# A routed feed-forward kernel: order of the split products, and transposes joined with gate logits

**Trace summary.** One profiled execution on the slowest core, in us unless ns is written; L12 is line 12 of the kernel. 1 busy time (PEld: TensorE's weight loads), 2 busy tenths in 40 slices (PEclk: granted clock), 3 DMA queues, 4 the chain that ended last, 5 costly groups with the idle time before them and its releaser, 6 DMA issues.

```text
span 650.9 us, 11145 instructions
## 1 busy us (share of the span) xinstructions
PE 601.0 (92%) x3284; PEld 496.3 (76%) x3284; DVE 478.6 (74%) x1081; ACT 509.4 (78%) x982; POOL 394.6 (61%) x404
## 2 busy tenths in 40 slices
PE   8889999999999999998999999997899969999992
PEld 7578887877888878877788788875788857777872
DVE  6997865699877997698868996594575935576672
ACT  4898787887888889787888888784797847878871
POOL 5665577444875478446844487677555565577154
PEclk9999999999999999999999999999899978999997
DMA  8310044747966797768967697777766777699940
GB/s 227 101 46 21 7 120 123 253 164 274 350 222 225 280 337 256 240 253 315 330 198 264 239 341 251 247 274 276 273 209 207 279 291 282 186 271 315 344 173 32
DMA packets 74009, 148.01 MB, mean 227 GB/s; under 512 B 8743, under 2 KB 42718, under 8 KB 69470
## 3 DMA queue, kind: packets, MB, share of 16 engines
q1 hardware_dynamic: 66116, 135.17, 59.2%
q0 software_dynamic: 7360, 11.87, 6.5%
q10 hardware_dynamic: 474, 0.28, 0.2%
HBM read 37.42 MB, written 13.14 MB: 78 GB/s over the span
## 4 chain that ended last, share of the span: by engine, by line
PE 60%; DVE 21%; issue 7%; ACT 3%; DMA 3%; POOL 3%; SPq 2%; another core or an unknown queue 1%; DVEq 0%; POOLq 0%; ACTq 0%
PE y L1607 10%; PE z L1587 9%; PE z L1593 9%; PE y L1609 9%; PE y L1608 9%; PE z L1590 8%; DVE h_lo L1406 7%; PE spare L1509 4%; DVE weighted L1326 3%; PE misc L1531 2%; POOL out_dram L896 2%; DVE ema L1338 2%; ACT z L1045 1%; PE misc L1530 1%; DMA rows<-in_L_ffn_W_dram 1%
## 5 line engine op out<-in xcount | busy, mean ns | idle before, releaser
L1406 DVE TENSOR_TENSOR h_lo<-z,h_hi 128x512 fp32r<-128x512 f32 (+1 forms) x432 | 250.9, 593 | 100.2 <-ACT h_hi L1048 71.0
L1045 ACT ACTIVATE z<-z,w_job 128x512 f32<-128x512 f32 (+1 forms) x368 | 213.2, 579 | 81.3 <-PE z L1593 63.4
L1048 ACT CAST h_hi<-z 128x512 fp32r<-128x512 f32 (+1 forms) x432 | 221.8, 513 | 13.7
L862 POOL TENSOR_TENSOR state<-state,weighted 128x512 f32<-128x512 f32 (+1 forms) x90 | 107.9, 1199 | 100.3 <-DVE weighted L1326 99.1
L1607 PE MATMUL y<-h_hi,w_job 128*128 128x512 f32 (+1 forms) x368 | 134.6, 366 | 26.4 <-DVE h_lo L1406 19.9
L1587 PE MATMUL z<-cur_hi,w_job 128*128 128x512 f32 (+2 forms) x368 | 137.9, 375 | 0.2 <-DMA w_job<-w_all 0.2
L1608 PE MATMUL y<-h_lo,w_job 128*128 128x512 f32 (+1 forms) x368 | 129.6, 352 | 0.0
L1609 PE MATMUL y<-h_hi,w_job 128*128 128x512 f32 (+1 forms) x368 | 129.5, 352 | 0.0
L1590 PE MATMUL z<-cur_lo,w_job 128*128 128x512 f32 (+2 forms) x368 | 129.3, 351 | 0.0
L1593 PE MATMUL z<-cur_hi,w_job 128*128 128x512 f32 (+2 forms) x368 | 129.1, 351 | 0.0
L882 POOL DMA_INDIRECT sorted_rows<-rows,position_i x96 | 102.2, 1065 | 31.7 <-issue 18.0
(11 more groups left out here) (173 smaller groups left out, 798.2 us busy)
## 6 DMA issues: line engine op xcount, KB each, us to landing
w_job<-w_all SPq DMA_DIRECT2D x35, 1026.5 KB
w_job<-w_all SPq DMA_DIRECT2D x57, 514.5 KB
w_job<-w_all SPq DMA_DIRECT2D x57, 512.0 KB
gate_bc<-gate_rows SPq DMA_DIRECT2D x71, 256.0 KB
rows<-sorted_rows SPq DMA_DIRECT2D x24, 266.0 KB, 3.3
gate_bc<-gate_rows SPq DMA_DIRECT2D x37, 128.0 KB
sorted_rows<-rows,position_i POOLq DMA_INDIRECT x96
rows<-wide_rows SPq DMA_DIRECT2D x4, 266.0 KB, 3.1
```

Of the source, the lines that this page charges most:

```text
L862: pool.tensor_tensor(state[job.g][:, cols_at], before, weighted[:, j % TR, 0:job.n], ALU.add).then_inc(added, 1)
L1045: nc.scalar.activation(zs, zs, ACT.Gelu_apprx_tanh, bias=bias).then_inc(gelu_done, 1)
L1048: nc.scalar.copy(h_hi[:, s % ZR, 0:job.n], zs).then_inc(hi_act, 1)
L1406: dve.tensor_tensor(h_lo[:, s % ZR, 0:job.n], zs, hs.bitcast(F32), ALU.subtract).then_inc(lo_done, 1)
```

**Timings so far.**

| what | value |
|---|---|
| median of three runs | 651.03 us |
| the profiled execution's own time | 652.58 us |
| its span in the trace | 650.9 us |
| PE busy (matmuls) | 601.0 us, 92% |
| ACT busy | 509.4 us, 78% |
| DVE busy | 478.6 us, 74% |
| POOL (GpSimd) busy | 394.6 us, 61% |
| chain that ended last | PE 60%, DVE 21%, issue 7%, ACT 3%, DMA 3%, POOL 3% |
| mean granted TensorE clock | 0.983 of full speed |
| ACT copy out of `spare`, 128x512, median | 593 ns |
| ACT copy out of `spare`, 64x128 or 16x128, median | 258 ns |

**Reference program.**

```python
def routed(x, Wg, bg, W1, b1, W2, b2):      # R = 4 rounds, E = 4 experts, H = 128, F = 512
    cur = x
    for r in range(R):
        flat = cur.reshape(-1, h)
        logits = flat @ Wg[r] + bg[r]
        vals, idx = jax.lax.top_k(logits, 2)
        w = jax.nn.softmax(vals, axis=-1)
        cw = jnp.sum(jax.nn.one_hot(idx, E) * w[..., None], axis=1)
        hmid = gelu(jnp.einsum('nh,ehf->enf', flat, W1) + b1[:, None, :])
        y = jnp.einsum('enf,efh->enh', hmid, W2) + b2[:, None, :]
        cur = cur + jnp.einsum('ne,enh->nh', cw, y).reshape(b, s, h)
    return cur
```

**Modification.** In the `up` and `down` products the matmul that reads the low part of the activation comes last of the three, and the wait for that low part stands right ahead of it. The first two wait for the high part alone. In phases 0 to 5 a block's four transposes and its eight logit products are replaced by eight products, two for each tile of 128 tokens: the tile's high and then its low part as weights, against one moving operand of 136 columns, the identity beside the gate weights' high and low parts. Two tiles go into `spare` at a time (`R`), and ACT copies rows and logits together to `rows`, which is eight columns wider. DVE reads the logits from `rows` instead of PSUM. The tables are changed: in the sorted phases the parts that work out the gates come up to two steps later, and the steps from the gate weights to the first scatters one or two sooner. Several small buffers are laid into others. The diff, cut:

```diff
-RW = 133
+LOGITS = 2 * E
+XL = P + LOGITS
+ID_COL = XL
+GATE_COL = XL + 1
+RW = XL + 1 + E
 WIDE = RW + P
-ID_COL = 128
-GATE_COL = 129
+PAIR_TILES = 2
...
 SORTED = {
-    "P": (43, 45, 51, 53), "P copy": (46, 48, 53, 57), "P split": (44, 46, 49, 55),
-    "P logits": (46, 51, 54, 57), "I": (46, 52, 55, 59), "I copy": (49, 55, 59, 62),
+    "P": (43, 45, 51, 53), "P split": (44, 46, 49, 55), "R": (47, 48, 50, 51, 54, 55, 57, 58),
+    "R copy": (50, 51, 53, 54, 57, 58, 60, 61), "I": (46, 52, 56, 59), "I copy": (49, 55, 59, 62),
     "I split": (47, 56, 59, 63), "G": 49, "G copy": 52, "ema": (22, 25, 27, 30, 34, 36), "ema tanh": 36,
-    "A": 39, "A add": 41, "gates": (7, 8, 8, 10), "tanh": 13, "weights": 15, "count": 16, "ranks": 15,
-    "places": (17, 18), "pairs": (22, 22), "order": 23, "pick": 27, "jobs": 31, "table": 35,
-    "scatter": (19, 20, 20, 20, 21, 23, 24, 24, 25, 27, 31, 33, 35, 35, 40, 42), "ema 2": (2, 3, 4, 5, 6, 9),
+    "A": 39, "A add": 41, "gates": (8, 9, 10, 11), "tanh": 14, "weights": 14, "count": 15, "ranks": 14,
+    "places": (16, 17), "pairs": (21, 22), "order": 23, "pick": 27, "jobs": 31, "table": 35,
+    "scatter": (18, 19, 19, 20, 21, 23, 24, 24, 25, 27, 29, 31, 33, 35, 39, 40), "ema 2": (2, 3, 4, 5, 6, 9),
     "ema tanh 2": 8, "A 2": 11, "A add 2": 14}
...
     "first gates": ((0, 0, 1, 1), (9, 9, 10, 10), (27, 28, 29, 29)), "first tanh": (3, 12, 31),
-    "first weights": (3, 11, 30), "G": (4, 12, 30, 38), "G copy": (6, 14, 34, 42), "P": (22, 35, 54, 64),
-    "P copy": (25, 40, 57, 67), "P split": (23, 36, 53, 68), "P logits": (26, 37, 57, 69),
-    "I": (55, 61, 59, 63), "I copy": (59, 64, 62, 66), "I split": (59, 63, 63, 67), "sorted G": 57,
-    "sorted G copy": 60, "gates": (24, 24, 26, 27), "tanh": 28, "weights": 28, "count": 28, "ranks": 27,
+    "first weights": (3, 11, 30), "G": (4, 12, 30, 38), "G copy": (6, 14, 34, 42), "P split": (23, 36, 53, 68),
+    "R": (26, 27, 37, 39, 57, 58, 69, 70), "R copy": (29, 30, 40, 42, 60, 61, 72, 73), "pick weights": 20,
+    "I": (55, 61, 59, 63), "I copy": (58, 64, 62, 66), "I split": (59, 63, 63, 67), "sorted G": 60,
+    "sorted G copy": 63,
...
-            COPY_AT["P", _p, _b] = ph(_p, steps_of(_p)["P copy"][_b])
             S_AT["P", _p, _b] = ph(_p, steps_of(_p)["P split"][_b])
-            L_AT["P", _p, _b] = ph(_p, steps_of(_p)["P logits"][_b])
+            for _k in range(_b * TILES // PAIR_TILES, (_b + 1) * TILES // PAIR_TILES):
+                T_AT["R", _p, _k] = ph(_p, steps_of(_p)["R"][_k])
+                COPY_AT["R", _p, _k] = ph(_p, steps_of(_p)["R copy"][_k])
...
+            def pick_weights(r):
+
+                if r == 1:
+                    pool.tensor_copy(ident_wg[:, 0:P], ident[:])
+                else:
+                    pool.wait_ge(spare_full, T_TURN["R", 2 * r - 3, NT // PAIR_TILES - 1] + 1)
+                pool.tensor_copy(ident_wg[:, P:XL], wg_split[:, r].rearrange("p s e -> p (s e)").bitcast(F32)
+                                 ).then_inc(picked_wg, 1)
...
-                    dst = rows[g][:, tiles_of(b), 0:H]
-                    src = spare[:].rearrange("p (t h) -> p t h", h=H)
+                    tiles = tiles_at(name)
+                    dst = rows[g][:, tiles[0]:tiles[-1] + 1, 0:XL]
+                    src = spare[:, 0:len(tiles) * XL].rearrange("p (t w) -> p t w", w=XL)
                 nc.scalar.copy(dst, src).then_inc(spare_free, 1)
...
                 if part == 0:
-                    misc_written("gates", n)
+                    if key[0] == "N":
+                        misc_written("gates", n)
+                        by_hi, by_lo = (logit_ps[g][:, here, k, :] for k in range(2))
+                    else:
+                        dve.wait_ge(spare_free, T_TURN["R", key[1], NT // PAIR_TILES - 1] + 1)
+                        by_hi, by_lo = (rows[g][:, here, P + k * E:P + (k + 1) * E] for k in range(2))
                     bias = bg_bc[:, r:r + 1, :].broadcast_to([P, nt, E])
-                    dve.tensor_tensor(lg[:, here, :], logit_ps[g][:, here, 0, :], bias, ALU.add).then_inc(gate_step, 1)
+                    dve.tensor_tensor(lg[:, here, :], by_hi, bias, ALU.add).then_inc(gate_step, 1)
                     dve.wait_ge(gate_step, g0 + 1)
-                    dve.tensor_tensor(lg[:, here, :], logit_ps[g][:, here, 1, :], lg[:, here, :],
-                                      ALU.add).then_inc(logits_taken, 1)
+                    dve.tensor_tensor(lg[:, here, :], by_lo, lg[:, here, :], ALU.add).then_inc(logits_taken, 1)
...
+            def rows_and_logits(name):
+
+                p, k = name[1:]
+                g, r = PHASES[p]
+                pe.wait_ge(cur_ready, S_TURN["P", p, k * PAIR_TILES // TILES] + 1)
+                pe.wait_ge(picked_wg, r + 1)
+                for i, t in enumerate(tiles_at(name)):
+                    here = slice(t * P, (t + 1) * P)
+                    dst = spare[:, i * XL:(i + 1) * XL]
+                    pe.matmul(dst, cur_hi[g][:, here], ident_wg[:], start=True, stop=False)
+                    ins = pe.matmul(dst, cur_lo[g][:, here], ident_wg[:], start=False, stop=True)
+                ins.then_inc(spare_full, 1)
...
                     if job.kind in ("F", "H"):
-                        pe.wait_ge(cur_ready, S_TURN["I", job.p, job.b] + 1)
+                        pe.wait_ge(cur_hi_ready, splits(("I", job.p, job.b)))
...
-                pe.matmul(dst, hi, cur_lo[job.g][:, here], start=False, stop=False)
-                if s == 0:
+                    pe.matmul(dst, hi, cur_lo[job.g][:, here], start=False, stop=False)
                     pe.wait_ge(w_lo, 1)
-                pe.matmul(dst, lo, cur_hi[job.g][:, here], start=False, stop=True).then_inc(z_full, 1)
+                    pe.matmul(dst, lo, cur_hi[job.g][:, here], start=False, stop=True).then_inc(z_full, 1)
+                    return
+                pe.matmul(dst, lo, cur_hi[job.g][:, here], start=False, stop=False)
+                if c == 0 and job.kind in ("F", "H"):
+                    pe.wait_ge(cur_ready, S_TURN["I", job.p, job.b] + 1)
+                pe.matmul(dst, hi, cur_lo[job.g][:, here], start=False, stop=True).then_inc(z_full, 1)
...
-                pe.wait_ge(lo_done, s + 1)
+                pe.wait_ge(hi_act, s + 1)
                 hi, lo = w2(job, c)
                 dst = y[:, j % YR, 0:job.n]
                 pe.matmul(dst, hi, h_hi[:, s % ZR, 0:job.n], start=(c == 0), stop=False)
-                pe.matmul(dst, hi, h_lo[:, s % ZR, 0:job.n], start=False, stop=False)
-                ins = pe.matmul(dst, lo, h_hi[:, s % ZR, 0:job.n], start=False, stop=(c == FC - 1))
+                pe.matmul(dst, lo, h_hi[:, s % ZR, 0:job.n], start=False, stop=False)
+                pe.wait_ge(lo_done, s + 1)
+                ins = pe.matmul(dst, hi, h_lo[:, s % ZR, 0:job.n], start=False, stop=(c == FC - 1))
                 if c == FC - 1:
```

More of the change, by code:

```diff
@@ L110, in add_on_dve @@
     return JOBS[j].p == LAST
-def hi_on_dve(s):
-    return s % FC in (() if JOBS[s // FC].kind == "X" else ())
 def ph(p, n):
@@ L137 @@
     "first gates": ((0, 0, 1, 1), (9, 9, 10, 10), (27, 28, 29, 29)), "first tanh": (3, 12, 31),
[3 rows of a table removed]
-    "sorted G copy": 60, "gates": (24, 24, 26, 27), "tanh": 28, "weights": 28, "count": 28, "ranks": 27,
+    "first weights": (3, 11, 30), "G": (4, 12, 30, 38), "G copy": (6, 14, 34, 42), "P split": (23, 36, 53, 68),
+    "R": (26, 27, 37, 39, 57, 58, 69, 70), "R copy": (29, 30, 40, 42, 60, 61, 72, 73), "pick weights": 20,
+    "I": (55, 61, 59, 63), "I copy": (58, 64, 62, 66), "I split": (59, 63, 63, 67), "sorted G": 60,
+    "sorted G copy": 63, "gates": (24, 24, 26, 27), "tanh": 28, "weights": 28, "count": 28, "ranks": 27,
     "places": (31, 32), "pairs": (43, 45), "order": 46, "pick": 49, "jobs": 49, "table": 52,
@@ L148 @@
 LAST_PHASE = {
-    "P": (38, 40, 47), "P add": (39, 41, 49), "finish": (40, 42, 50), "idents": 1,
-    "Q": (54, 55), "Q add": (57, 58),
-    "Q finish": (57, 58)}
+    "P": (38, 40, 46), "P add": (39, 41, 48), "finish": (40, 42, 49), "idents": 1,
+    "Q": (53, 55), "Q add": (55, 58), "Q finish": (55, 58)}
 BEFORE_LAST = {
@@ L173 @@
     for _b in range(NB):
-        T_AT["P", _p, _b] = ph(_p, steps_of(_p)["P"][_b])
         T_AT["I", _p + 1, _b] = ph(_p, steps_of(_p)["I"][_b])
@@ L178 @@
         if _p in FINAL_PHASES:
+            T_AT["P", _p, _b] = ph(_p, SORTED["P"][_b])
             ADD_AT["P", _p, _b] = ph(_p, BEFORE_LAST["P add"][_b])
         else:
-            COPY_AT["P", _p, _b] = ph(_p, steps_of(_p)["P copy"][_b])
             S_AT["P", _p, _b] = ph(_p, steps_of(_p)["P split"][_b])
-            L_AT["P", _p, _b] = ph(_p, steps_of(_p)["P logits"][_b])
+            for _k in range(_b * TILES // PAIR_TILES, (_b + 1) * TILES // PAIR_TILES):
+                T_AT["R", _p, _k] = ph(_p, steps_of(_p)["R"][_k])
+                COPY_AT["R", _p, _k] = ph(_p, steps_of(_p)["R copy"][_k])
```

(47 more changed lines are left out.)

**Outcome.** New time over old: 1.029, so slower.

The changed kernel took 678.56 us (median of 10 runs, 666.21 to 685.32), the kernel before 650.94 us (10 runs on the same chip, 649.88 to 655.1). The ratio is 1.029 with a 95% interval of 1.0248 to 1.0331: slower by 2.9%. (The ratio compares undisturbed runs only; so it is smaller than that of the two medians.) The profiled execution took 674.97 us with a span of 673.3 us, 22.4 us more than before's.

What follows compares the result with a forecast made beforehand. The prediction took PE, busy for 92% of the span, to bound the kernel. It summed 651 - 10 (joined product) - 6 (order) + 4 (copies and buffer turns) = 639 us, with a range from 629 to 658 us.

Steps and rivals of the forecast that it cites:

- The joined product: Phases 0 to 5, 24 blocks: eight products of 136 columns take 0.92 us a block for 1.34, saving 10 us.
- The rival that was named: Joined product's 136-column products take 0.24 us each, a block 1.95; kernel 664 us; chance 0.20 for slower by over 1%.
- The order of the products: In `up` and `down`, low part needed two matmuls later; PE waited 23.1 us for it; 6 us counted as saved.
- The copies of ScalarE (ACT) in two pieces: ACT copies each block in two pieces, some 0.38 us each; with closer turns on the spare buffer, charged 4 us.
- The sooner gate chain: Sorted phases, steps from gate weights to first scatters come sooner: ends no visible wait of PE, counted as nothing.

**Why the prediction was wrong.**

The prediction was 639 us, 12 us faster, with a range up to 658 us; the kernel became 2.9% slower. Of its four terms the gain of the order and the size of the copies hold, the gain of the joined product is there on TensorE (PE) but not at the end, and the move that was set to nothing decided. In what follows a phase is one round of one group of tokens, and its steps are numbered from 0.

- **The joined product, said to save 10 us: right as work of PE, not seen in the time.** It was taken at 0.92 us a block for 1.34; the trace shows 0.88. The parts of a phase where these products stand got shorter by 1.64 us in phases 1 to 4 of the changed kernel (27.40 for 29.04), where 0.42 us for each of four blocks is 1.68. But with the back half of the gate chain put back, the kernel has the join and the new order and takes 0.991 of the time before; with the new order alone it takes 0.987. In phases 1 to 4 the parts with these products take 29.10 us in the first of the two and 29.38 in the second, so the saving is hardly left, and steps 8 to 24 take 19.9 us for 18.0. VectorE (DVE) waits there 8.0 us in all for the copy of rows and logits that it now reads. That wait is not the reason: with the whole chain later it was gone, and steps 8 to 24 still took 19.9 us and the kernel 0.992. What takes the saving back is open.
- **The rival that was named, a product of 136 columns at four times the time per column of the wide ones, 0.24 us each, 664 us:** not so. These products start 0.11 us apart. That is about the distance of products of 256 columns, 0.12 us, so by column they are 1.8 times as slow as those of 512 columns (0.23 us), and the 0.92 us a block already counted with that. The time came near the rival's for another reason.
- **The order of the products, said to save 6 us: right, a little small.** With the new order alone the kernel takes 0.987 of the time before, 8.7 us less; PE's wait for the low part fell from 23.1 to 6.4 us.
- **The copies of ScalarE (ACT) in two pieces, charged 4 us:** a piece takes 393 ns, estimated 380, so the work is as charged. What it costs at the end wasn't measured by itself.
- **"The sooner gate chain ends no wait of PE that I can see, so it counts nothing": this step failed.** The change brings the back half of the gate chain (weights, count, ranks, places, pairs and scatters) forward in each sorted phase. It is true that the move ends no wait. It makes some, and those are the outcome. With this back half put back by one or two steps, and the rest of the change kept, the kernel goes from 1.029 to 0.991 of the time before: 3.8 points. The other way round, the kernel before with the new order goes from 0.987 to 1.044 when only these steps are brought forward. Two kernels without the move and two with it, with and without the joined product: the main cause of the slowdown is the back half of the gate chain, one or two steps sooner.

How a move of one step costs that much is seen in two places. First, PE takes its work in order. The `ranks` products, which work on VectorE's count of the tokens by pair of experts, now stand ahead of where VectorE has that count, and everything behind them stands too: PE waited 8.5 us for the count in 5 waits, for 0.5 us before, and steps 14 to 16 of a phase take 4.52 us for 2.32. VectorE is late in part because at the new step its gate weights fall into a GpSimd add of 1.29 us: they take 0.93 us for 0.21, and the count still has an add of 0.68 us and a low part of 0.68 us ahead of it. The Trainium skill, page "SBUF — State Buffer", section "SBUF: two separate sides", says that VectorE and GpSimd share a pair of ports as an exclusive lock, held for the whole instruction, which a VectorE operation with two inputs in SBUF needs against a GpSimd one that reads SBUF. By that rule the gate weights have to end just behind the add; the trace agrees, 231.18 and 231.10 us. But this meeting is not the main cost. With only ranks, places and scatters put back the gate weights still take 0.94 to 0.95 us in each of phases 1 to 4, PE no longer waits for the count, and the kernel takes 1.003: 2.6 of the 3.8 points are back. The other 1.1 go with VectorE's own weights, count and pairs.

Second, and larger, steps 24 to 32, a job of 256 columns and one of 512, take 15.3 us in phases 1 to 4, for 9.3 before and 9.1 with the back half put back. There ScalarE begins its gelus late, up to 1.4 us idle with z written, and PE waits for them: the sum of PE's waits without a releaser at the first product of y went from 5.9 to 15.9 us, and 4.2 us more are put down to ScalarE. Half the bytes for the weights of the narrow jobs left 14.2 us, and behind the first step of a job ScalarE doesn't wait for weights at all, so these loads are not it. With all scatters moved to step 32 and later, those steps fell to 8.8 us, in phases 5 and 6 too, where the kernel before already had 17.5: so this part needs scatters beside or ahead of it. Yet the scatters' own table alone, put back with the ranks left where they were, leaves 1.038. The scatters of before run beside the same steps in phases 1 to 4 and cost nothing there. Nor does the wait for the count by itself tip the phase over: with the whole chain later PE still waits 4.5 us for it, in 6 waits, and steps 24 to 32 take 10.0 us; with the new order and the sooner back half but no join it waits 5.0 us, in 6 waits, and they take 17.7. What the kernels with slow steps 24 to 32 share (12.1 to 17.7 us, mean of phases 1 to 4) is the ranks at step 14 and the places at 16 and 17, with scatters following at once; all others take 8.8 to 10.3 us. How a scatter delays a signal between PE and ScalarE, and why a chain one step sooner is enough to bring it about in phases 1 to 4, is not settled; no run shows it.

Could it have been seen ahead? The change moved `ranks` from step 15 to 14 and the `count` that feeds it from 16 to 15; the kernel before already had a wait of 0.5 us there once, so in one phase at least no slack was left. And its phases 5 and 6 were 7.6 us longer than 1 to 4, with 8.2 us more in steps 24 to 32: a slowness that the other phases could take on was there to be read. Both were reason for a rival of its own. If each of phases 1 to 4 became as long as 5 and 6, that is 30 us more: as an estimate 651 + 30 = 681 us, and 669 with the 12 us of gains.

**What to carry to other kernels.**

A product that waits for another engine's result stands in an in-order queue: moving it a step sooner can cost whatever its input is then late, in every phase. So for each moved step ask not only which wait it ends but which it makes: find its input's producer, what stands in that engine's queue at the new step, and which GpSimd operation runs beside it. When some phases of a kernel are slower than others that run the same jobs, read why before predicting a change of their timing; a small shift can make the other phases as slow. And judge a bundle by its parts: here one good part (1.3%) was hidden by a move of a few numbers in a table. Test a mechanism that you have seen in a trace in the same way: the slow gate weights were easy to see, and with them still there most of the loss could be taken away.

**What the runs showed of the hardware.**

- A VectorE operation of 128x64 with two inputs in SBUF took 0.21 us alone and 0.93 to 0.95 us where it began inside a GpSimd add of 1.3 us. A cast of 128x16 from float32 to int32, with one input, took 0.17 us alone and 0.83 where it began inside such an add.
- Four products of 136 columns, two tiles, cost 0.44 us, so 0.11 us each, where a product of 256 columns takes 0.12 and one of 512 takes 0.23. From 512 to 256 columns the time goes with the width; below that it hardly falls.
- While GpSimd issued indirect scatters (most of them 0.95 to 1.0 us each), ScalarE began gelus 0.4 to 1.4 us after it had gone idle although their z was written, at full granted clock and with a DMA share of 0.66 to 0.80. In the same steps with all scatters moved behind them PE was busy without a gap.
- In one kernel PE was busy for only 2.25 us of a stretch of 3.93 at the whole clock, 2.4 GHz; in the two stretches behind it the granted clock read 0.60 and then 0.50, which is the lower of its two levels, 1.2 GHz.
